# Rounding and subtracting the third query group one row tile later in a one-core attention and expert kernel

## The chip, the cores and the metric

The kernel runs on one core of a Trainium2 chip. The metric is the device time of one execution in microseconds (us). Five engines matter: TensorE (PE in the rows, with PEld for its weight loads), VectorE (DVE), ScalarE (ACT), GpSimd (POOL) and the engine that issues transfers (SP). Each works through its own instructions in order, and they wait for each other by semaphores.

## What is computed

The input is 32 batches of 375 rows of 192 numbers in float32. A scoring step keeps the best 262 rows of each batch. An attention layer with 12 heads of 16 columns follows, and then a layer of 8 experts of which each row takes two.

```
attn = einsum('bhnd,bhmd->bhnm', q, k)
attn = einsum('bhnm,hg->bgnm', attn, w_l) + b_l      # heads are mixed before the softmax
attn = softmax(attn)
attn = einsum('bhnm,hg->bgnm', attn, w_w) + b_w      # and after it
out  = einsum('bhnm,bhmd->bnhd', attn, v) @ w_proj + b_proj
h = x_kept + out
h = h + experts(layernorm(h))                         # top 2 of 8 by a router
```

## The kernel before, in words

The program has three stages: the choice of rows, a loop over the 32 batches with the attention and the router, and a loop over 138 tiles of the experts. The change is in the second stage.

In that stage a batch has 12 x 262 = 3144 rows of scores, cut into 25 **row tiles** of 128 (`RT`, the last has 72). Each engine has a function `body` that runs over the row tiles r = 0 to 24, and the stages of a row tile are laid out with lags. In row tile r:

- TensorE makes the scores of tile r (`scores`, L1012), transposes the probabilities of tile r - 3 (`turn`, L1021) and multiplies a head's probabilities with the values (`av`, L1035). Head h is done in two parts j = 0 and 1. Head 6 has its part 1 in row tile 20, head 7 its parts in tiles 21 and 22, head 8 in 23 and 24. `scores` of tile 0 of the next batch uses the same memory bank as tile 24, so it waits for the exponential of tile 24. An `av` waits until VectorE has added up the result two parts before, since its bank is used again.
- VectorE takes the row maxima (`row_max`, L1324), a reciprocal (L1329), adds up one part of a head (`accumulate`, L1348; one row tile after the `av`), and makes the low part of the probabilities of tile r - 3 (`p_lo_out`, L1335).
- ScalarE makes the high part of the probabilities of tile r - 3 (`p_hi_out`, L831), the exponential of tile r (`exp_out`, L824) and the scaling of tile r - 1 (`row_scale`, L804).

Numbers that go into the fast matmul are split into a rounded high part and a low part that is the difference. For the queries this is done in four groups g = 0 to 3 of three heads, in two halves j of 128 partitions each (the second low part has 64 rows). GpSimd multiplies the queries by the mixing weights (`q_scaled`, L623), ScalarE rounds a half (`q_hi`, L818), VectorE subtracts (`q_lo`, L1294). Groups 0 to 2 are made for the next batch during this batch. A table, `HALF_SLOTS` (L396), says in which row tile the rounding of a half stands on ScalarE; `halves` reads it, and VectorE's subtraction stands one row tile later:

```
for bb, g, j in halves(b, r, 0, nxt, this, prev):   # ScalarE, at the end of row tile r
    q_hi(bb, g, j)
for bb, g, j in halves(b, r, 1, nxt, this, prev):   # VectorE, after p_lo_out of row tile r
    q_lo(bb, g, j)
```

VectorE has further work at fixed row tiles, for the batch before: the router in tiles 18 to 22 (`route_out`, `route_rank`, `route_hot` in tile 20, `route_weights` in tile 22), the slots in tiles 23 and 24 (`slot_out`, `slot_pick`). ScalarE has a small exponential for the router (`soft2`, L848) in tile 21. GpSimd makes the normalized rows of the batch after the next (`hn_make`, L604) late in the batch, and then waits to send the slots (L670).

Of the kernel before, what the change touches and what calls it, by code (L numbers as in the profile page):

```python
# [50 lines left out]
def last_tile(h):  # L51

    return (KEEP * (h + 1) - 1) // 128
# [38 lines left out]
def build(nc, x, gamma, beta, tok_w, tok_b, w_qkv, b_qkv, w_l, b_l, w_w, b_w, w_proj, b_proj,  # L92
          router_wT, WgT, WuT, WdT, out, xs, who, n_rows):
    outer = ExitStack()
    with outer:
# [297 lines left out]

        HALF_SLOTS = {(0, 0): 11, (0, 1): 12, (1, 0): 15, (1, 1): 16, (2, 0): 19, (2, 1): 20, (3, 0): 2, (3, 1): 3}  # L396
        assert all(HALF_SLOTS[g, j] > last_tile(GH * g + GH - 1) for g in range(NG - 1) for j in range(2))

        def halves(b, r, behind, nxt, this, prev):

            return [(b + 1 if g < NG - 1 else b, g, j) for (g, j), at in HALF_SLOTS.items()
                    if at + behind == r and (nxt if g < NG - 1 else this and prev)]
# [1205 lines left out]
```

How the kernel before makes its waits and increments, by code:

```python
            def sync(self, apart=None):  # L327
                if apart is not None:
                    wait_apart(self.eng, self.sem, self.base + self.n, apart)
                else:
                    self.eng.wait_ge(self.sem, self.base + self.n)
# [8 lines left out]
        def wait_apart(eng, signal, value, passed):  # L340
            eng.wait_ge(signal, value)
            eng.sem_inc(passed, 1)
# [1 line left out]
        def wait(eng, signal, value):  # L345
            if not isinstance(value, int) or value > 0:
                eng.wait_ge(signal, value)
# [62 lines left out]
        @block.sync  # L411
# [22 lines left out]
                sp.dma_start(ww[p:p + D, j, :], w_w[:, hd].partition_broadcast(D)).then_inc(w_loaded, 16)  # L434
                sp.dma_start(bw[p:p + D, j:j + 1], b_w[hd:hd + 1].partition_broadcast(D)).then_inc(w_loaded, 16)
            for row in BL_ROWS:
                sp.dma_start(blr[row:row + 1, :], b_l.rearrange("(o h) -> o h", o=1)).then_inc(w_loaded, 16)
            sp.wait_ge(blank_ready, 1)
            for k in range(BLANKS):
                sp.dma_start(who.rearrange("(k p n) o -> k p n o", p=128, n=128)[k], nobody[:]).then_inc(ids_zeroed, 16)
# [12 lines left out]
            def store(b):  # L454
                sp.wait_ge(hres_ready, b + 1)
                sp.dma_start(out[bass.ds(b * KEEP, 2 * TILE), :].rearrange("(t p) w -> p t w", p=TILE), hres[:, 0:2, :]).then_inc(h_stored, 16)
                sp.dma_start(out[tok_rows(b, 2), :], hres[0:SIZES[2], 2, :]).then_inc(h_stored, 16)
                sp.wait_ge(n2_ready, b + 1)
```

## Time and profile before

| what | value |
|---|---|
| median of three runs | 3109.95 us (3105.68 to 3111.53) |
| the profiled execution's own time | 3109.37 us |
| its span, first to last instruction | 3107.6 us |
| TensorE busy over the span | 87% |
| VectorE, ScalarE, GpSimd busy | 66%, 57%, 55% |
| mean granted TensorE clock | 0.987 |

The span is what the trace covers; 1.8 us of the execution's own time lie around it. The busy shares are means over three stages with different limits, so that they don't tell what bounds one of them.

### The profile page before, as it was taken

The page shows a single profiled execution, that of the slowest core. Times are in us where ns is not written, and L with a number is a line of the kernel's source. Part 1 is how long each engine was busy: PE and PEld are TensorE (multiplying, and loading weights), DVE is VectorE, ACT ScalarE, POOL GpSimd, SP SyncE. Part 2 cuts the span into 40 slices and gives each one's busy share as a digit, 9 for nine tenths or more (in the row PEclk, how much of TensorE's full clock was granted, in tenths as well). Part 3 has the DMA queues.
Part 4 walks back from the last instruction along what each step waited for, and adds up shares of the span by engine and source line. Part 5 has one row for each costly group of instructions (what it writes and reads, how often), then busy time and mean ns, then how long its engine had stood idle before and what let it go on. Part 6 is the DMA issues. An engine that isn't in the chain of part 4 may idle for free.

```text
span 3107.6 us, 74198 instructions
## 1 busy us (share of the span) xinstructions
PE 2699.1 (87%) x19873; PEld 2547.9 (82%) x19874; DVE 2062.1 (66%) x6572; ACT 1779.1 (57%) x4780; POOL 1708.1 (55%) x1851
## 2 busy tenths in 40 slices
PE   0122999999999999999999999997499999999998
PEld 0111999999999999999999999997388888888887
DVE  6874788888888888888888888887433333333332
ACT  0122777777777777777777777775433333333333
POOL 1377466666665665665665665653244444444444
PEclk9999999999999999999999999999699999999999
DMA  3321000000000000000000000002622222222222
GB/s 105 75 66 35 7 18 14 14 17 14 14 17 14 14 17 14 14 17 14 14 17 14 15 18 13 16 13 66 187 37 38 35 37 37 35 36 37 36 35 32
DMA packets 129757, 98.73 MB, mean 32 GB/s; under 512 B 53677, under 2 KB 118858, under 8 KB 129594
## 3 DMA queue, kind: packets, MB, share of 16 engines
q0 software_dynamic: 42032, 41.71, 8.4%
q1 hardware_dynamic: 87690, 56.62, 6.8%
q8 instruction: 14, 0.23, 0.0%
q14 instruction: 21, 0.17, 0.0%
HBM read 58.94 MB, written 39.05 MB: 32 GB/s over the span
## 4 chain that ended last, share of the span: by engine, by line
PE 72%; DVE 12%; issue 6%; POOL 4%; SPq 3%; DMA 2%; ACT 1%; DVEq 1%; POOLq 0%; ACTq 0%
PE bank L1035 16%; PE bank L1150 16%; PE bank L1012 13%; PE bank L1166 9%; PE bank L1021 6%; PE bank L1159 3%; SPq L419 3%; PE bank L982 3%; POOL xs L577 3%; DVE p_lo L1335 2%; PE bank L1045 2%; DVE oT L1348 2%; DVE qh L1294 2%; PE bank L991 1%; DVE nmax L1324 1%
## 5 line engine op out<-in xcount | busy, mean ns | idle before, releaser
L1012 PE MATMUL bank<-kT,qh 128*128 (+1 forms) x4000 | 647.4, 292 | 60.6 <-ACT prob L824 54.9
L1035 PE MATMUL bank<-p_hi,vs 88*128 88x262 f32 x3456 | 672.0, 303 | 27.3 <-DVE oT L1348 25.9
L1012 PEld LDWEIGHTS bank<-kT,qh 128*128 128x128 f32 x4000 | 543.0, 188 | 68.4 <-issue 67.2
L831 ACT ACTIVATE p_hi<-bank 88x384 fp32r<-88x384 f32 (+1 forms) x800 | 382.0, 477 | 317.8 <-PE bank L1021 313.4
L1035 PEld LDWEIGHTS bank<-p_hi,vs 88*128 88x128 f32 x3456 | 489.7, 189 | 47.6 <-issue 34.0
L1324 DVE TENSOR_REDUCE nmax<-bank 128x1 f32<-128x262 f32 (+1 forms) x800 | 339.6, 425 | 197.3 <-PE bank L1012 171.7
L1150 PE MATMUL bank<-wgu,x_hi 128*128 x1242 | 465.0, 428 | 1.4 <-DVE x_lo L1540 1.4
L922 ACT ACTIVATE sg<-bank 128x256 f32<-128x256 f32 x414 | 159.2, 384 | 522.4 <-PE bank L1150 522.4
L824 ACT ACTIVATE prob<-bank,nmax 128x262 f32<-128x262 f32 (+1 forms) x800 | 379.4, 474 | 134.0 <-DVE nmax L1324 128.0
L1546 DVE TENSOR_TENSOR hh<-sg,bank 128x256 f32<-128x256 f32 x414 | 174.3, 421 | 402.9 <-ACT sg L922 402.9
L1335 DVE TENSOR_TENSOR p_lo<-bank,p_hi 88x384 fp32r<-88x384 f32 (+1 forms) x800 | 431.1, 539 | 2.7 <-ACT p_hi L831 2.6
L1035 PE MATMUL bank<-p_lo,vs 88*128 88x262 f32 x2304 | 404.8, 284 | 0.0
L804 ACT ACTIVATE prob<-prob,rz 128x262 f32<-128x262 f32 (+1 forms) x800 | 404.3, 505 | 0.4 <-DVE rz L1329 0.4
L726 POOL DMA_INDIRECT out<-yo,to_row x138 | 221.0, 1601 | 331.0 <-DVE yo L1553 296.6
L623 POOL TENSOR_TENSOR q_full<-qs,wl 128x786 f32<-128x786 f32 x256 | 381.3, 1510 | 33.3 <-DVE qh L1294 17.7
L670 POOL DMA_INDIRECT who<-who_out,slot_u x192 | 239.0, 1245 | 275.3 <-DVE idc L1437 215.2
L1021 PE MATMUL bank<-ident,prob 128*88 128x128 f32 x2400 | 388.4, 270 | 0.0
L1348 DVE SCALAR_TENSOR_TENSOR oT<-bank,ww,oT 128x262 f32<-128x262 f32 x704 | 330.5, 470 | 1.6 <-PE bank L1035 1.6
L1035 PEld LDWEIGHTS bank<-p_lo,vs 88*128 88x128 f32 x2304 | 331.3, 189 | 0.0
L1150 PE MATMUL bank<-wgu,x_lo 128*128 x828 | 329.2, 398 | 0.0
L1166 PE MATMUL bank<-wd,hT 128*128 x1656 | 291.7, 326 | 1.1 <-ACT hT L928 1.1
L1166 PEld LDWEIGHTS bank<-wd,hT 128*128 128x128 f32 x1656 | 276.1, 190 | 14.0 <-issue 1.4
(192 smaller groups left out, 4495.0 us busy)
## 6 DMA issues: line engine op xcount, KB each, us to landing
xe<-x SPq DMA_DIRECT2D x32, 281.2 KB
wgu<-WgT SPq DMA_DIRECT2D x8, 768.0 KB, 13.2
wgu<-WuT SPq DMA_DIRECT2D x8, 768.0 KB, 14.6
wd<-WdT SPq DMA_DIRECT2D x1, 4608.0 KB, 29.6
x_in<-xs SPq DMA_DIRECT2D x32, 133.4 KB
x_res<-xs SPq DMA_DIRECT2D x32, 132.0 KB
out<-hres SPq DMA_DIRECT2D x32, 132.0 KB
n_rows<-n SPq DMA_DIRECT2D x32, 132.0 KB
```

The costliest lines, as they stand in the source:

```text
L623: pool.tensor_tensor(q_full[:, g % 2, j, :].rearrange("p (h n) -> p h n", h=GH), qs[:, j, :].unsqueeze(1).to_broadcast([128, GH, KEEP]), w ...
L804: nc.scalar.activation(prob[0:n, r % P_RING, 0:KEEP], prob[0:n, r % P_RING, 0:KEEP], ACT.Copy, scale=rz[0:n, r:r + 1]).then_inc(prob_ready, 1)
L824: nc.scalar.activation(prob[0:n, r % P_RING, 0:KEEP], bank[r % 2][0:n, 0:KEEP], ACT.Exp, bias=nmax[0:n, r:r + 1], accum_out=zsum[0:n, r:r ...
L831: nc.scalar.activation(p_hi[:, :, 128 * r:128 * r + n], bank[2 + r % 2][0:TILE, 0:384].rearrange("p (t q) -> p t q", t=3)[:, :, 0:n], ACT. ...
L1012: ins = pe.matmul(bank[r % 2][0:n, 0:KEEP], qh[:, q, 128 * r:128 * r + n], kT[:, bass.ds((b & 1) * 4 * KEEP + k * KEEP, KEEP)], start=(i = ...
L1021: ins = pe.transpose(bank[2 + r % 2][0:TILE, 128 * t:128 * t + n], prob[0:n, r % P_RING, TILE * t:TILE * t + TILE], ident[0:n, 0:n])
L1035: ins = pe.matmul(bank[4 + j][:, 0:KEEP], vs[:, t, part], p[:, t, at], start=(n == 0 and t == 0), stop=(n == len(products) - 1 and t == 2))
L1150: ins = pe.matmul(bank[k][:, 0:2 * PF].rearrange("p (w f) -> p w f", w=2), xT, wgu[:, :, bass.ds(at * F + tile * E * F + k * PF, PF)], sta ...
L1166: ins = pe.matmul(bank[7][:, 0:C], hT[:, c, :], wd[:, bass.ds(at * (F // 128 * C) + c * C, C)], start=(c == 0), stop=(c == F // 128 - 1))
L1324: dve.tensor_reduce(nmax[0:n, r:r + 1], bank[r % 2][0:n, 0:KEEP], AX.X, ALU.max, negate=True).then_inc(max_done, 1)
L1335: dve.tensor_tensor(p_lo[:, :, at], bank[2 + r % 2][0:TILE, 0:384].rearrange("p (t q) -> p t q", t=3)[:, :, 0:n], p_hi[:, :, at].bitcast(F ...
L1348: ins = dve.scalar_tensor_tensor(out=oT[:, j, :], in0=bank[4 + j][:, 0:KEEP], scalar=ww[:, j, h:h + 1], in1=oT[:, j, :], op0=ALU.mult, op1 ...
```

## The change

The third query group (g = 2) has its two halves in row tiles 20 and 21 on ScalarE, where it had 19 and 20; VectorE's two subtractions follow from tiles 20 and 21 to 21 and 22. The number of instructions is the same on every engine, and the order on TensorE, GpSimd and SP too.

```
-        HALF_SLOTS = {(0, 0): 11, (0, 1): 12, (1, 0): 15, (1, 1): 16, (2, 0): 19, (2, 1): 20, (3, 0): 2, (3, 1): 3}
+        HALF_SLOTS = {(0, 0): 11, (0, 1): 12, (1, 0): 15, (1, 1): 16, (2, 0): 20, (2, 1): 21, (3, 0): 2, (3, 1): 3}
```

On VectorE, in the loop over the batches, row tile 20 ends as follows before. L1335 is `p_lo_out`, L1294 `q_lo`, L1404 to L1407 `route_hot`, and the last row is the row maximum of tile 21.

```order
L1335 TENSOR_TENSOR p_lo<-bank,p_hi 88x3x128
L1293 ISA
L1294 TENSOR_TENSOR qh<-q_full,qh 128x786
L331 REGISTER_ALU
L1404 TENSOR_TENSOR oh<-iota,ixf 88x24 x2
L331 REGISTER_ALU
L1406 TENSOR_TENSOR ohs<-oh 88x24
L331 REGISTER_ALU
L1407 TENSOR_TENSOR ohs<-ohs,valid 88x24
L331 REGISTER_ALU
L1323 REGISTER_ALU
L1324 TENSOR_REDUCE nmax<-bank 128x1
```

At the same place after the change, from the last operation of `route_hot` in tile 20 to the row maximum of tile 22.

```order
L1407 TENSOR_TENSOR ohs<-ohs,valid 88x24
L331 REGISTER_ALU
L1323 REGISTER_ALU
L1324 TENSOR_REDUCE nmax<-bank 128x1
L1329 RECIPROCAL rz<-zsum 128x1
L1343 REGISTER_ALU
L1348 SCALAR_TENSOR_TENSOR oT<-bank,ww,oT 128x262
L1335 TENSOR_TENSOR p_lo<-bank,p_hi 88x3x128
L1293 ISA
L1294 TENSOR_TENSOR qh<-q_full,qh 128x786
L1323 REGISTER_ALU
L1324 TENSOR_REDUCE nmax<-bank 128x1
```

The first half's subtraction has moved from ahead of `route_hot` in tile 20 to the end of tile 21, behind the maximum, the reciprocal, the accumulation and the low part of that tile. The second half's has moved in the same way from the end of tile 21 to the end of tile 22, ahead of `route_weights` (L1414 and on).

On ScalarE, in the same loop, the difference begins at the end of row tile 19. L831 is the high part, L824 the exponential, L804 the scaling, L818 `q_hi`, L848 `soft2`.

```order
 L824 ACTIVATE prob,zsum<-bank,nmax 128x262
 L804 ACTIVATE prob<-prob,rz 128x262
+L831 ACTIVATE p_hi<-bank 88x3x128
+L822 REGISTER_ALU
+L824 ACTIVATE prob,zsum<-bank,nmax 128x262
+L804 ACTIVATE prob<-prob,rz 128x262
 L816 ISA
 L818 ACTIVATE qh<-q_full 128x786
+L848 ACTIVATE ed<-dl 88x3
 L831 ACTIVATE p_hi<-bank 88x3x128
```

The first half's rounding now has tile 20's three operations ahead of it, and `soft2` of tile 21 behind it. The second half's stands behind tile 21's three operations.

## Rows read from the trace of the kernel before

**Rows 1.** The head of the profile's page.

```profile
span 3107.6 us, 74198 instructions
```

**Rows 2.** TensorE's waits, batches 1 to 30: us in total, times, longest us.

```profile
PE bank L1012 <- ACT prob L824: 46.0, 30, 1.5
PE bank L1035 <- DVE oT L1348: 25.9, 30, 0.9
```

**Rows 3.** TensorE's timeline, one batch, tiles 21 to 0: start us, us, [idle before <-releaser].

```profile
1043.72 0.76 PE L1012 MATMUL bank<-kT,qh 128*128 x5
...
1045.95 0.78 PE L1012 MATMUL bank<-kT,qh 128*128 x5
...
1047.91 0.60 PE L1035 MATMUL bank<-p_hi,vs 88*128 88x262 f32 x3 [0.86 <-DVE oT L1348]
...
1051.78 0.49 PE L1021 MATMUL bank<-ident,prob 128*88 128x128 f32 x3
1052.14 0.60 PE L1035 MATMUL bank<-p_hi,vs 88*128 88x262 f32 x3
...
1054.64 0.95 PE L1012 MATMUL bank<-kT,qh 128*128 x5 [1.54 <-ACT prob L824]
```

**Rows 4.** VectorE's timeline of the same batch, row tiles 18 to 24.

```profile
1039.17 0.43 DVE L1324 TENSOR_REDUCE nmax<-bank 128x1 f32<-128x262 f32 x1 [0.25 <-PE bank L1012]
...
1045.08 0.96 DVE L1294 TENSOR_TENSOR qh<-q_full,qh 128x786 fp32r<-128x786 f32 x1
1045.96 0.27 DVE L1404 TENSOR_TENSOR oh<-iota,ixf 88x24 f32<-88x24 f32 x2
...
1046.88 0.43 DVE L1324 TENSOR_REDUCE nmax<-bank 128x1 f32<-128x262 f32 x1 [0.22 <-PE bank L1012]
...
1047.30 0.47 DVE L1348 SCALAR_TENSOR_TENSOR oT<-bank,ww,oT 128x262 f32<-128x262 f32 x1
1047.69 0.54 DVE L1335 TENSOR_TENSOR p_lo<-bank,p_hi 88x384 fp32r<-88x384 f32 x1
1048.15 0.96 DVE L1294 TENSOR_TENSOR qh<-q_full,qh 64x786 fp32r<-64x786 f32 x1
1049.04 0.41 DVE L1324 TENSOR_REDUCE nmax<-bank 128x1 f32<-128x262 f32 x1
...
1050.30 0.19 DVE L1414 TENSOR_SCALAR ed<-ed 88x3 f32<-88x3 f32 x1
...
1051.11 0.43 DVE L1324 TENSOR_REDUCE nmax<-bank 128x1 f32<-128x262 f32 x1
...
1051.53 0.47 DVE L1348 SCALAR_TENSOR_TENSOR oT<-bank,ww,oT 128x262 f32<-128x262 f32 x1
...
1053.37 0.42 DVE L1324 TENSOR_REDUCE nmax<-bank 72x1 f32<-72x262 f32 x1 [0.23 <-DVE run L1428]
```

**Rows 5.** ScalarE's timeline of the same batch, row tiles 20 to 22.

```profile
1045.15 0.85 ACT L818 ACTIVATE qh<-q_full 128x786 fp32r<-128x786 f32 x1
...
1045.99 0.47 ACT L831 ACTIVATE p_hi<-bank 88x384 fp32r<-88x384 f32 x1
1047.35 0.48 ACT L824 ACTIVATE prob<-bank,nmax 128x262 f32<-128x262 f32 x1 [0.88 <-DVE nmax L1324]
...
1048.22 0.47 ACT L831 ACTIVATE p_hi<-bank 88x384 fp32r<-88x384 f32 x1
```

**Rows 6.** GpSimd's timeline of the same batch.

```profile
1043.83 6.64 POOL L604 TENSOR_SCALAR hn<-x_in 88x192 f32<-88x192 f32 x6 [0.30 <-POOL q_full L623]
1056.48 1.12 POOL L670 DMA_INDIRECT who<-who_out,slot_u  x1 [6.01 <-DVE idc L1437]
```

**Rows 7.** The same subtraction and its neighbours on GpSimd ahead of the loop (timelines).

```profile
282.17 4.66 POOL L604 TENSOR_SCALAR hn<-x_in 88x192 f32<-88x192 f32 x6 [4.42 <-DMA x_in<-xs]
...
302.42 2.23 POOL L623 TENSOR_TENSOR q_full<-qs,wl 128x786 f32<-128x786 f32 x1
303.38 2.10 DVE L1294 TENSOR_TENSOR qh<-q_full,qh 128x786 fp32r<-128x786 f32 x1
```

**Rows 8.** Line 1294 over the whole trace: duration ns min/median/max.

```profile
L1294 DVE TENSOR_TENSOR qh<-q_full,qh x256: 955/962/2269, 298.3 to 2109.1; 128x786 fp32r<-128x786 f32 x128
```

## The prediction, made before the changed kernel ran

> **What bounds the kernel now.** I read the page's head first: the span is 3107.6 us [rows 1], and only the loop over the batches is touched. Then TensorE's waits over batches 1 to 30, because TensorE is the busiest engine. Only two of them count, and each comes once a batch [rows 2]: the multiplication by the values (L1035) waits for VectorE's accumulation, 25.9 us in 30 times, and the scores (L1012) wait for ScalarE's exponential, 46.0 us in 30 times. Together that is 72 us, 2.3% of the span, and it is all that a better order could win here.
>
> TensorE's timeline of one batch says where they stand [rows 3]. The wait of 0.86 us is in row tile 22, before part 1 of head 7. The wait of 1.54 us is before the scores of tile 0 of the next batch, which need the exponential of tile 24.
>
> Then I asked whom those two are really waiting for, with VectorE's timeline of the same stretch [rows 4]. The reader is to see that its last wait for TensorE is at 1039.17, in tile 18. From there to the row maximum of tile 24 at 1053.37 it has no pause but the short ones between its own dependent operations. (The pause of 0.22 us before 1046.88 is put down to TensorE, but the scores that this maximum reads had ended at 1043.72 + 0.76 = 1044.48 [rows 3]; it is the sequel of `route_hot`, of the same size as the 0.23 us after `slot_out` in the last of [rows 4].) So VectorE runs behind, by 2.4 us at tile 21 and, with the scores of tile 22 done at 1045.95 + 0.78 = 1046.73, by 2.3 us at tile 22. **Until tile 18 TensorE sets the pace, from tile 18 to tile 24 VectorE does**, and the next batch starts when VectorE has got through tile 24's maximum and ScalarE through its exponential. Both waits of TensorE are the same lateness of VectorE, seen at two places.
>
> **The change, part by part.** Nothing is removed and nothing added. In 31 batches (the last one makes no next group) two subtractions on VectorE and two roundings on ScalarE move by one row tile.
>
> *VectorE.* I cut the stretch from 1045.08 to 1051.11 into pieces, from start to start [rows 4]:
>
> - first subtraction: 1045.96 - 1045.08 = 0.88
> - `route_hot`: 1046.88 - 1045.96 = 0.92
> - tile 21, maximum to low part: 1048.15 - 1046.88 = 1.27
> - second subtraction: 1049.04 - 1048.15 = 0.89
> - tile 22, maximum to low part: 1050.30 - 1049.04 = 1.26
> - `route_weights`: 1051.11 - 1050.30 = 0.81
>
> The sum is 6.03 us. The change orders them as `route_hot`, tile 21, first, tile 22, second, `route_weights`. The new starts are: `route_hot` 1045.08; maximum of tile 21 at 1046.00; first subtraction 1047.27; maximum of tile 22 at 1048.15; second subtraction 1049.41; `route_weights` 1050.30, as before. Maximum of tile 23 at 1051.11, as before, and tile 24 at 1053.37. This holds if no piece has to wait at its new time, which has to be gone through:
>
> - The maxima come 0.88 and 0.89 us earlier, and their scores are there 1.5 us (1044.48) and 1.4 us (1046.73) ahead of that. No wait.
> - The low part of tile 21 (for tile 18) stands 0.81 us behind the maximum (1047.69 - 1046.88), at 1046.81. Its high part is at 1045.99 on ScalarE and takes 0.47 [rows 5]: done at 1046.46, as ScalarE's order around it is the same but for which half is rounded. No wait.
> - The low part of tile 22 (for tile 19) comes at 1048.15 + 0.81 = 1048.96. On ScalarE the exponential of tile 21 starts 0.47 us after its maximum does (1047.35 - 1046.88), now at 1046.47; from it to the next high part are 0.87 us (1048.22 - 1047.35); in between now stands the second rounding, at most 0.84 us (1045.99 - 1045.15, with `soft2` in it) [rows 5]. High part at 1048.18, done at 1048.65: 0.31 us to spare. This is the thinnest of the margins.
> - The subtractions need their roundings: the first is done by 1046.00 (1045.15 + 0.85), 1.27 us ahead, the second starts at 1047.34 and is done by 1048.19, 1.2 us ahead.
>
> *TensorE.* Part 1 of head 7 starts 0.61 us after the start of the accumulation that it waits for (1047.91 - 1047.30). That accumulation moves to 1046.00 + 0.42 = 1046.42, so the multiplication may start at 1047.03, and TensorE is free at 1047.91 - 0.86 = 1047.05. **The wait of 0.86 us goes**, and TensorE runs 0.86 us ahead. Then it comes to part 1 of head 8 in tile 24: the transposes ahead of it, at 1051.78 before, end at 1050.92 + 0.49 = 1051.41. The accumulation of head 7, part 1, is behind the maximum of tile 23 and stays at 1051.53, so this multiplication can't start before 1051.53 + 0.61 = 1052.14, just where it started before. **The wait comes back two tiles later with about 0.7 us.** From there all is as before: exponential of tile 24, 1.54 us of waiting, scores of tile 0 at 1054.64. Gain per batch: 0.
>
> *Who else waits for the moved halves.* TensorE reads group 2 first in row tile 12 of the next batch, more than ten row tiles away. GpSimd's next use of that query buffer stands behind its work on the values, which waits for tiles 5 and 6 of the next batch. No DMA is issued by the moved steps, and no queue is passed. Cost 0. In batch 0 there is no router work, so the same 0 is taken there; an error would count once, not 30 times.
>
> *GpSimd beside VectorE.* This is the one cost that the replay does not hold. `hn_make` on GpSimd runs from 1043.83 for 6.64 us [rows 6], where the same six operations took 4.66 us alone [rows 7]; in those 6.64 us lie both subtractions, and they took 0.96 each [rows 4], the median of all 256 being 962 ns [rows 8]. So where the two meet now, GpSimd gives way, and has 6.01 us of idle time after it [rows 6]. But ahead of the loop a subtraction took 2.10 us beside `q_scaled` [rows 7]: GpSimd's operation ran from 302.42 to 304.65, and the subtraction ended 0.83 us after that. So VectorE can be the one that is held up. After the change the subtractions meet other operations of `hn_make` than before, at 1047.27 and 1049.41. The lower bound is 0 (the same six operations in the same loop cost VectorE nothing), the upper one 2.10 - 0.96 = 1.14 us for each of 62. I take 0, the nearest row being the same pair of instructions in the same loop.
>
> The Trainium skill has a rule on this that speaks against the change: by "SBUF — State Buffer", section "Who interferes with whom", a VectorE instruction with two inputs in SBUF contends with a GpSimd instruction that reads SBUF, and whichever issues first blocks the other until it has finished. The rows ahead of the loop agree with it; those in the loop agree only if the subtraction is the first to issue both times. By the rule alone, a subtraction that falls into a running `hn_make` operation waits for its end, and the sum would be that of the third rival below, not 0.
>
> **Sum.** 3107.6 us of span with 0 added, 3109.4 us by the execution's own time. That lies 0.6 us under the median of the three runs, so I forecast 3110.0.
>
> **The rivals.** About 0.2% (6.2 us, or 0.2 us a batch) is what a measurement of this kernel can tell from no change.
>
> 1. *Faster: the 0.86 us are kept.* For it: [rows 2] show the wait as TensorE's, and it does go from tile 22. It would give 25.9 us, 3084. Against it: it needs the exponential of tile 24 to come earlier, and that hangs on VectorE's 14.2 us without a wait (1039.17 to 1053.37), whose sum is unchanged. Chance 0.05.
> 2. *ScalarE's second rounding makes the high part of tile 19 late.* The margin is 0.31 us. What goes beyond it falls on VectorE, so on the end of the batch: if the rounding cost twice its 0.84 us there, 0.5 us x 31 = 16 us, 3126. All that could be done with it stands in rows, so 0.03.
> 3. *Slower: GpSimd holds VectorE up.* Without the stretching in tile 20, the fifth operation of `hn_make` would start near 1043.83 + 2 x (4.66 / 3) = 1046.94, a third of a microsecond before the first subtraction at 1047.27. If GpSimd then keeps its hold to the end of that operation (about 1.0 us, by 4.66 us for three pairs of a wide and a narrow one), VectorE waits some 0.65 us in each of 30 batches: 20 us, 3130. It decides from 0.2 us a batch on. For it: the 2.10 us of [rows 7]. Against it: in tiles 20 and 21 both meetings left VectorE at 0.96; and `route_hot`, which now stands at 1045.08 where the subtraction stood, will delay the operations of `hn_make` by some of that, so that the meeting may be another one. Chance 0.14, of which half is a shorter hold of 0.2 to 0.4 us a batch (3116 to 3122).
>
> **How the numbers follow.** No change has the remaining 0.78. Faster by over 0.2%: 0.05. Slower: 0.03 + 0.14, less the part of these that stays under 0.2 us a batch, 0.01, so 0.16; within 0.2%: 0.79. The range goes from 3104 (the forecast less the 6 us by which runs of one kernel scatter) to 3122, the end of the shorter holds; left out are rival 1 and the long holds, together 0.15.
>
> **What the profile after would show.** Right: VectorE's starts at 1046.00, 1047.27, 1048.15 and 1049.41 relative to the same batch; no idle time before L1324 in tiles 21 to 23; TensorE's wait of L1035 for L1348 still 30 times, but in tile 24 and of about 0.7 us (some 21 us in all instead of 25.9); the wait of L1012 for L824 unchanged at 46 us; the batches' period unchanged. Wrong: if that second wait shrinks, rival 1; if L1335 shows waits for L831, rival 2; if L1294's median rises above 962 ns or its durations split, rival 3.

## The result, and the profile after

The changed kernel took 3128.46 us (median of 5 runs, 3124.78 to 3133.46) against 3109.59 us before: a ratio of 1.0066, with a 95% interval of 1.0051 to 1.0081. It is slower by 0.66%. The profiled execution has a span of 3129.3 us, 21.7 us more than in [rows 1].

TensorE's waits first, over batches 1 to 30 as in [rows 2].

```profile
PE bank L1012 <- ACT prob L824: 46.2, 30, 1.6
PE bank L1035 <- DVE oT L1348: 21.6, 32, 0.7
```

TensorE waits *less* than before: 4 us less on L1035, the same on L1012. This is the row that was forecast. So the loss is not in the waits. VectorE's timeline at the end of batch 2 answers to [rows 4].

```profile
464.09 0.26 DVE L1404 TENSOR_TENSOR oh<-iota,ixf 88x24 f32<-88x24 f32 x2
...
465.17 0.43 DVE L1324 TENSOR_REDUCE nmax<-bank 128x1 f32<-128x262 f32 x1 [0.23 <-DVE ohs L1407]
...
466.44 0.96 DVE L1294 TENSOR_TENSOR qh<-q_full,qh 128x786 fp32r<-128x786 f32 x1
467.33 0.42 DVE L1324 TENSOR_REDUCE nmax<-bank 128x1 f32<-128x262 f32 x1
...
468.59 0.96 DVE L1294 TENSOR_TENSOR qh<-q_full,qh 64x786 fp32r<-64x786 f32 x1
469.48 0.15 DVE L1414 TENSOR_SCALAR ed<-ed 88x3 f32<-88x3 f32 x1
...
470.24 0.43 DVE L1324 TENSOR_REDUCE nmax<-bank 128x1 f32<-128x262 f32 x1
```

From `route_hot` to the maximum of tile 23 are 470.24 - 464.09 = 6.15 us, where the replay had 6.03. The pieces are in the forecast order, with no new pause (the 0.23 us behind `route_hot` was 0.22 in [rows 4]), and both subtractions take 0.96 us beside GpSimd. VectorE is 0.12 us later here, over 30 batches 2 to 4 us.

TensorE's timeline of the same place goes on into batch 3.

```profile
469.48 0.77 PE L1012 MATMUL bank<-kT,qh 128*72 x5
...
471.28 0.60 PE L1035 MATMUL bank<-p_hi,vs 88*128 88x262 f32 x3 [0.71 <-DVE oT L1348]
...
473.77 0.95 PE L1012 MATMUL bank<-kT,qh 128*128 x5 [1.52 <-ACT prob L824]
...
475.67 0.86 PE L1035 MATMUL bank<-p_hi,vs 88*128 88x262 f32 x3
476.33 1.29 PE L1012 MATMUL bank<-kT,qh 128*128 x5
477.42 0.84 PE L1021 MATMUL bank<-ident,prob 128*88 128x128 f32 x3
...
479.64 0.86 PE L1012 MATMUL bank<-kT,qh 128*128 x5
```

The wait of 0.71 us has moved to tile 24, and the wait of 1.52 us follows 2.5 us after it, from start to start of what was released. What comes next was in no rival: from 475.6 on TensorE's own instructions are slow. Five score multiplications take 1.29 us where they take 0.77, three transposes 0.84 where [rows 3] have 0.49, and at 479.64 they are fast again. The busy time and the granted clock of these stretches say why (the last three figures of a row are the granted clock, the DMA share and GB/s).

```profile
472.00:475.60 3.60, 2.08 (x17) 1.81 (x16) 2.89 (x15) 1.50 (x6) 0.00 (x0) 1.00 0.01 4
475.60:479.02 3.42, 3.42 (x18) 3.38 (x18) 1.87 (x6) 1.67 (x6) 2.78 (x3) 0.50 0.02 1
479.02:482.40 3.38, 3.38 (x33) 3.38 (x33) 2.20 (x7) 2.96 (x10) 2.73 (x3) 1.00 0.02 1
```

After the two waits the granted clock fell from 1.00 to 0.50, from 2.4 to 1.2 GHz, and TensorE issued 18 multiplications where the next stretch of about the same length has 33. The same view over whole batches, from the first maximum of one to that of the next, shows how often.

```profile
416.90:475.03 58.13, 55.74 (x469) 54.61 (x468) 48.87 (x157) 43.44 (x120) 35.88 (x36) 1.00 0.07 15
475.03:534.84 59.81, 57.37 (x467) 56.25 (x466) 48.90 (x157) 43.51 (x120) 35.24 (x36) 0.96 0.07 15
534.84:594.29 59.45, 57.10 (x471) 55.94 (x470) 48.92 (x157) 43.31 (x120) 35.18 (x36) 0.98 0.07 15
594.29:652.39 58.10, 55.70 (x469) 54.59 (x468) 48.88 (x157) 43.41 (x120) 35.51 (x36) 1.00 0.07 15
...
sum 1764.54, PE 1693.14 PEld 1659.45 DVE 1466.05 ACT 1302.21 POOL 1051.06; mean PE 56.44 PEld 55.32 DVE 48.87 ACT 43.41 POOL 35.04
```

Of the 30 rows 13 have a clock under 1.00, and they take 59.7 us in the mean; the other 17 take about 58.1. There are 13 slow stretches, one of them 6.8 us long and the others 3.4. In the kernel before all 30 rows have 1.00, 58.03 us a batch:

```profile
sum 1741.03, PE 1668.75 PEld 1638.95 DVE 1462.26 ACT 1300.74 POOL 1078.99; mean PE 55.63 PEld 54.63 DVE 48.74 ACT 43.36 POOL 35.97
```

So of the 23.5 us that the 30 batches lost, 13 x 1.66 = 21.6 are in the batches with a slowed clock (20 if the 0.1 us that every batch lost is taken off them first), and the rest is the 0.1 us a batch. It isn't one unlucky execution: the 5 runs of the changed kernel lie between 3124.8 and 3133.5 us, and all 59 runs of the kernel before, taken beside these and the later experiments, between 3104.2 and 3111.5.

### The profile page after: what moved, and what is told of

Same layout as the page of the kernel before. It is cut to its first block, busy times and chain, and to the rows that moved or that the text cites. A ratio compares the mean times of both kernels' runs of the same rounds, so it can differ in the third digit from the quotient of the medians.

```text
span 3129.3 us, 74198 instructions
## 1 busy us (share of the span) xinstructions
PE 2722.9 (87%) x19873; PEld 2567.8 (82%) x19874; DVE 2066.3 (66%) x6572; ACT 1780.2 (57%) x4780; POOL 1680.5 (54%) x1851
## 4 chain that ended last, share of the span: by engine, by line
PE 81%; DVE 5%; issue 4%; POOL 4%; SPq 3%; DMA 2%; ACT 1%; DVEq 0%; POOLq 0%; ACTq 0%
PE bank L1035 21%; PE bank L1012 16%; PE bank L1150 16%; PE bank L1166 9%; PE bank L1021 8%; PE bank L1159 3%; SPq L419 3%; POOL xs L577 3%; PE bank L982 2%; PE bank L1045 2%; PE bank L991 1%; PE bank L999 1%; PE bank L1140 1%; PE bank L1061 1%; DVE p_lo L1335 1%
## 5 line engine op out<-in xcount | busy, mean ns | idle before, releaser
L1012 PE MATMUL bank<-kT,qh 128*128 (+1 forms) x4000 | 653.7, 294 | 60.7 <-ACT prob L824 55.0
L1035 PE MATMUL bank<-p_hi,vs 88*128 88x262 f32 x3456 | 681.5, 306 | 26.2 <-DVE oT L1348 21.6
L1012 PEld LDWEIGHTS bank<-kT,qh 128*128 128x128 f32 x4000 | 549.3, 191 | 68.4 <-issue 67.4
L831 ACT ACTIVATE p_hi<-bank 88x384 fp32r<-88x384 f32 (+1 forms) x800 | 381.3, 477 | 357.7 <-PE bank L1021 354.0
L1035 PEld LDWEIGHTS bank<-p_hi,vs 88*128 88x128 f32 x3456 | 498.5, 193 | 50.5 <-issue 39.6
L824 ACT ACTIVATE prob<-bank,nmax 128x262 f32<-128x262 f32 (+1 forms) x800 | 378.6, 473 | 114.7 <-DVE nmax L1324 105.0
L1335 DVE TENSOR_TENSOR p_lo<-bank,p_hi 88x384 fp32r<-88x384 f32 (+1 forms) x800 | 431.6, 539 | 6.7 <-ACT p_hi L831 6.5
L1035 PE MATMUL bank<-p_lo,vs 88*128 88x262 f32 x2304 | 408.7, 286 | 0.0
L804 ACT ACTIVATE prob<-prob,rz 128x262 f32<-128x262 f32 (+1 forms) x800 | 404.4, 506 | 0.4 <-DVE rz L1329 0.4
L670 POOL DMA_INDIRECT who<-who_out,slot_u x192 | 232.2, 1209 | 297.7 <-DVE idc L1437 238.4
L1035 PEld LDWEIGHTS bank<-p_lo,vs 88*128 88x128 f32 x2304 | 335.6, 191 | 0.0
```

The source lines that it names most:

```text
L804: nc.scalar.activation(prob[0:n, r % P_RING, 0:KEEP], prob[0:n, r % P_RING, 0:KEEP], ACT.Copy, scale=rz[0:n, r:r + 1]).then_inc(prob_ready, 1)
L824: nc.scalar.activation(prob[0:n, r % P_RING, 0:KEEP], bank[r % 2][0:n, 0:KEEP], ACT.Exp, bias=nmax[0:n, r:r + 1], accum_out=zsum[0:n, r:r ...
L831: nc.scalar.activation(p_hi[:, :, 128 * r:128 * r + n], bank[2 + r % 2][0:TILE, 0:384].rearrange("p (t q) -> p t q", t=3)[:, :, 0:n], ACT. ...
L1012: ins = pe.matmul(bank[r % 2][0:n, 0:KEEP], qh[:, q, 128 * r:128 * r + n], kT[:, bass.ds((b & 1) * 4 * KEEP + k * KEEP, KEEP)], start=(i = ...
L1035: ins = pe.matmul(bank[4 + j][:, 0:KEEP], vs[:, t, part], p[:, t, at], start=(n == 0 and t == 0), stop=(n == len(products) - 1 and t == 2))
L1335: dve.tensor_tensor(p_lo[:, :, at], bank[2 + r % 2][0:TILE, 0:384].rearrange("p (t q) -> p t q", t=3)[:, :, 0:n], p_hi[:, :, at].bitcast(F ...
```

## The experiments

Theory A: the clock falls because the two waits of TensorE now stand close to each other. Rival B: GpSimd holds VectorE up and the clock is a by-product. Rival C: it is one of the two waits by itself, at its new time.

### Work put into the shorter wait

```
+for again in range(2 if r == RT - 1 else 1):        # scores: tile 24 twice, the same values
     for i, (q, k) in enumerate(products):
         ins = pe.matmul(...)
```

On the changed kernel: 

> The changed kernel, with TensorE making the scores of row tile 24 twice (five more multiplications, some 0.6 us, which write the same values), so that its wait of 0.71 us ahead of head 8's second part is nearly filled with work. VectorE's maximum of tile 24 comes 2.2 us after these scores, so nothing later moves. Theory A (the granted clock falls because two waits of TensorE now stand within 4 us of each other): no stretch at half clock within the batches, mean clock back to 0.987, 3109 to 3114 us. Rival B (VectorE is held up by GpSimd, and the clock is a by-product): 3126 to 3130 us, as the changed kernel. Rival C (the clock falls because of the second wait alone, moved in time): stretches at half clock stay, 3128 us.

On the kernel before, as a control: 

> The kernel before, with the same second pass over the scores of row tile 24. The longer work takes from the wait of 1.54 us ahead of the next batch, which shrinks to about 1.0 us. A, B and C all say 3107 to 3112 us: the added work is free by itself, and it is no cure for anything here. Over 3118 us would say that the added work costs time, and fill_first would have to be read against that.

Measured: 3110.39 us, ratio 1.0010 (1.0000 to 1.0019), and for the control 3104.60 us, ratio 0.9995 (0.9986 to 1.0005). The waits of the first:

```profile
PE bank L1013 <- ACT prob L824: 46.5, 31, 1.5
PE bank L1036 <- DVE oT L1349: 0.3, 2, 0.2
```

**More work on TensorE took some 17 us off the changed kernel** (by the ratios, 1.0066 and 1.0010). VectorE's instructions are the same, so B falls. The wait of 1.5 us is still there in every batch and 26 of the 30 run at full clock, so C falls as the cause of the whole loss. But "no stretch at half clock" was too strong, and C isn't quite dead: four neighbouring batches are under 1.00, from three slow stretches, and each of these came around a wait of 1.54 us with no other wait of TensorE over 0.15 us in the 9 us before it. The second of them:

```profile
940.79 0.88 PE L1013 MATMUL bank<-kT,qh 128*128 x5 [1.54 <-ACT prob L824]
942.54:945.95 3.41, 3.41 (x18) 3.36 (x17) 1.97 (x6) 1.73 (x6) 2.71 (x3) 0.50 0.02 1
```

So the longer wait alone can bring the clock down; with the shorter one near it, it did so more often. The control says that the work itself is about free.

### Work put into the longer wait

```
+for again in range(2 if (h, j) == (8, 1) else 1):   # av: head 8's second part twice
     for n, (part, p) in enumerate(products):
```

> The changed kernel, with head 8's second part multiplied twice (six more multiplications, some 0.7 us), so that the wait of 1.54 us ahead of the next batch shrinks to about 0.8 us and the wait of 0.71 us in tile 24 stays. Theory A: fewer or no stretches at half clock, 3109 to 3116 us. Rival B: 3126 to 3130 us. If it is the wait of 0.71 us by itself, at its new place, that makes the clock fall: 3128 us.

Measured: 3109.37 us, ratio 1.0009 (1.0000 to 1.0019). The longer wait is halved and the shorter one stands where it stood after the change:

```profile
PE bank L1012 <- ACT prob L824: 23.9, 30, 0.8
PE bank L1036 <- DVE oT L1349: 21.6, 32, 0.7
```

Two of 30 batches are under 1.00, from one slow stretch across their border. So the shorter wait in tile 24 doesn't do it either. Most slow stretches of the changed kernel need both waits at their full length: with 0.6 to 0.7 us of one filled with work, the 13 become three or one.

### One half alone

```
-(2, 0): 20, (2, 1): 21          # in HALF_SLOTS, against the changed kernel
+(2, 0): 19, (2, 1): 21
```

> Only the second half of the third group moves, by one row tile (tiles 19 and 21). The first half's subtraction stands ahead of the routing work of tile 20 again, so TensorE's wait of 0.86 us is back in tile 22, and there is none in tile 24. Theory A: no stretch at half clock, 3107 to 3113 us. Rival B (the meeting with GpSimd costs): the second half meets GpSimd as in the changed kernel, so half the loss or more, 3119 to 3128 us.

Measured: 3142.63 us, ratio 1.0112 (1.0095 to 1.0129), outside what either theory gave, and slower than the whole change. VectorE's timeline shows a wait that neither kernel has at this place:

```profile
587.00 0.55 DVE L1335 TENSOR_TENSOR p_lo<-bank,p_hi 88x384 fp32r<-88x384 f32 x1 [0.45 <-ACT p_hi L831]
587.47 0.96 DVE L1294 TENSOR_TENSOR qh<-q_full,qh 64x786 fp32r<-64x786 f32 x1
```

This is the second rival, on which the whole change had 0.31 us to spare. With the first half back in tile 20 the exponential of tile 21 is as late as before, and the second rounding behind it makes the high part late: 0.45 us a batch. That lateness brings TensorE a third wait, in tile 24:

```profile
585.44 0.61 PE L1035 MATMUL bank<-p_hi,vs 88*128 88x262 f32 x3 [0.86 <-DVE oT L1348]
...
590.16 0.60 PE L1035 MATMUL bank<-p_hi,vs 88*128 88x262 f32 x3 [0.41 <-DVE oT L1348]
592.66 0.91 PE L1012 MATMUL bank<-kT,qh 128*128 x5 [1.54 <-ACT prob L824]
```

The wait in tile 22 is back as expected, but the expectation had no wait in tile 24, and 14 of 30 batches are under 1.00. The expectation failed at ScalarE; with a wait in tile 24, the slow batches fit A here too.

### The distance between the waits

```
+slots = {**HALF_SLOTS, (2, 0): 20, (2, 1): 20} if behind else HALF_SLOTS   # kernel before; VectorE: both in tile 21
```

> ScalarE as in the kernel before; on VectorE both subtractions of the third group stand in row tile 21 (20 and 21 before, 21 and 22 after the change). By the same replay VectorE's row tile 23 starts as before, and TensorE's shorter wait lands in tile 23, some 0.9 us long and about 3 us ahead of the longer one, between the kernel before (5 us ahead) and the changed one (1 us ahead). Theory A: 3107 to 3113 us if 3 us between the two waits is far enough, about 3128 us with stretches at half clock if it isn't. Rival B: as the changed kernel, 3126 us or more, since the subtractions have left tile 20.

Measured: 3116.35 us, ratio 1.0028 (1.0017 to 1.0040), between the two. TensorE's waits at the end of batch 6:

```profile
704.14 0.63 PE L1036 MATMUL bank<-p_hi,vs 88*128 88x262 f32 x3 [0.91 <-DVE oT L1349]
...
708.78 0.89 PE L1013 MATMUL bank<-kT,qh 128*128 x5 [1.53 <-ACT prob L825]
```

From start to start of what was released the two are 4.6 us apart. Before they were 6.7 us apart (1047.91 to 1054.64 [rows 3]) and 0 of 30 batches slowed down; here 5 of 30; after the change, at 2.5 us, 13. These are counts of one traced execution each, and the next experiment has another count at 2.5 us, so they show a direction and no law.

### GpSimd's two-input product beside the subtractions

```
+if nxt2:
+    hn_make(b + 2)
 if nxt:
     q_scaled(b + 1, 3)
-if nxt2:
-    hn_make(b + 2)
```

On the changed kernel: 

> The changed kernel, with GpSimd's last two steps swapped: it normalizes rows first and multiplies the fourth query group after that, so that VectorE's moved subtractions meet an operation with two inputs in SBUF of 1.5 us. It measures the third rival by itself. If GpSimd keeps its hold as ahead of the loop, a subtraction takes up to 2.1 us instead of 0.96, VectorE is later by 0.5 to 1.2 us a batch, and the time is 3140 to 3165 us. If GpSimd gives way as beside the normalization, 3126 to 3131 us.

On the kernel before: 

> The kernel before, with nothing but GpSimd's last two steps swapped. The router's difference loses 0.6 us; the second subtraction of the third group, near 1047.5 us of the batch shown, falls into GpSimd's product and takes 0.3 to 1.1 us longer. TensorE's shorter wait stays in tile 22, so no stretch at half clock by theory A. Sum between 0.6 us gained and 0.5 us lost a batch: 3090 to 3122 us; near 3140 us, as scaled_last, would say that the clock falls for another reason than the place of the wait.

Measured: 3144.85 us, ratio 1.0122 (1.0105 to 1.0139), and 3109.96 us, ratio 1.0008 (0.9998 to 1.0018). The first time lies in the forecast band for the wrong reason. VectorE's groups of the first, over batches 1 to 30:

```profile
L1294 DVE TENSOR_TENSOR qh<-q_full,qh 128x786 fp32r<-128x786 f32 x120 | 125.4, 1045 | 0.0
...
L1396 DVE TENSOR_TENSOR dl<-mx 88x3 f32<-88x3 f32 x30 | 6.1, 202 | 0.0
```

and the same line of the kernel before:

```profile
L1396 DVE TENSOR_TENSOR dl<-mx 88x3 f32<-88x3 f32 x30 | 23.2, 774 | 0.0
```

The subtraction of 128 rows of group 2 does get longer, to 1.30 us (the mean over four groups rises from 963 to 1045 ns). But the router's difference of three columns, which had run beside GpSimd's product, fell from 774 to 202 ns. So VectorE's stretch from tile 18 to tile 24 is *shorter* than before, by 0.25 us in the median, and the span is 35 us longer all the same: 28 of its 30 batches are under 1.00, and the mean clock is 0.971. (Seven of the 28 are no longer than before: a slow stretch that begins inside the last wait counts in two rows. The other 21 take 59.1 to 60.4 us.) Half of its slow stretches are 6.8 us long, such as this one:

```profile
1004.19:1011.01 6.82, 6.16 (x28) 6.08 (x29) 3.79 (x14) 2.50 (x8) 3.41 (x4) 0.50 0.01 0
```

Its two waits, 0.77 and 1.53 us, are 2.5 us apart, as after the change. With the same swap on the kernel before, no batch is under 1.00: there the shorter waits stand in tiles 22 and 23. This fits A well: the sum of TensorE's waits per batch is about the same in both, 2.3 and 2.5 us, and what differs is their place.

### The third group out of VectorE's busy stretch

```
-(2, 0): 20, (2, 1): 21, (3, 0): 2, (3, 1): 3
+(2, 0): 2, (2, 1): 3, (3, 0): 7, (3, 1): 8      # next_batch; `halves` now makes g = 2 in the batch that uses it
+(2, 0): 0, (2, 1): 2, (3, 0): 4, (3, 1): 6      # early_tiles
```

First: 

> The third group's halves leave the end of the batch: they are rounded in row tiles 2 and 3 of the batch that uses them (its tile 12 is the first to need them), and the fourth group's in tiles 7 and 8. If VectorE's work from tile 18 to tile 24 is what the batch waits for (theory A and the forecast alike), that stretch loses 0.88 + 0.89 = 1.77 us, TensorE's waits at the end of a batch shrink by as much, and 30 batches give 53 us: 3050 to 3065 us, with no stretch at half clock. If the lateness has another origin (rival B: GpSimd), 3100 to 3112 us.

Measured: 3103.94 us, ratio 0.9989 (0.9980 to 0.9999). Most of the gain went into a new wait:

```profile
PE bank L991 <- DVE hres L1365: 32.4, 30, 1.1
PE bank L1012 <- ACT prob L824: 24.1, 30, 0.8
PE bank L1035 <- DVE oT L1348: 0.3, 2, 0.2
```

The end of the batch is relieved as forecast: L1035's wait is gone and L1012's is halved. But the last subtraction of the fourth group (g = 3) now stands in tile 9 on VectorE, ahead of the sum (L1365) that TensorE's value product (L991) waits for.

Then: 

> As next_batch, with the halves of groups three and four rounded in row tiles 0, 2, 4 and 6 of the batch that uses them, so that VectorE subtracts in tiles 1, 3, 5 and 7, where it waited for TensorE, and not in tile 9 ahead of the sum that TensorE's value product waits for. If next_batch lost its gain to that new wait (1.08 us in each of 30 batches), it goes: 32 us less than next_batch, 3066 to 3080 us, with one wait of about 0.8 us at the end of a batch and no stretch at half clock. If the gain was lost elsewhere, 3095 to 3106 us.

Measured: 3055.95 us, ratio 0.9836 (0.9819 to 0.9852), 10 us better than the band: next_batch had lost more than the 32 us that showed as this wait. With the swap of GpSimd's steps on top: 

> As early_tiles, with GpSimd's last two steps swapped as in scaled_last. There the small difference of the router (line 1396, three columns) took 0.17 us in place of 0.77, because GpSimd's product of 1.5 us no longer ran beside it. If GpSimd's hold on VectorE costs 0.6 us a batch in the stretch that bounds it, TensorE's last wait shrinks by 0.3 to 0.6 us: 9 to 18 us below early_tiles. If the product now meets the router's other small operations and costs the same there, no change against early_tiles (within 6 us).

Measured: 3050.86 us, ratio 0.9821 (0.9805 to 0.9838). That is 5 us under early_tiles, within the "no change" that was allowed; the swap is worth little there. TensorE's waits in early_tiles:

```profile
PE bank L1012 <- ACT prob L824: 23.5, 30, 0.8
PE bank L1035 <- DVE oT L1348: 3.3, 20, 0.2
```

With the swap the last wait did not shrink, as the expectation had it, but grew, and where the 5 us come from was not followed:

```profile
PE bank L1012 <- ACT prob L824: 33.5, 30, 1.4
```

In early_tiles no wait of L991 is left, no batch is under 1.00, and a batch takes 56.3 us where it took 58.0: 1.7 us, nearly the 1.77 us of the two subtractions. Both versions beat the two kernels.

## Why the prediction was wrong

- **What bounds the kernel** was right. VectorE sets the pace from tile 18 to tile 24: taking its two subtractions out of there gave 1.7 us a batch (early_tiles).
- **The replay of VectorE** was right to 0.12 us in 6.03, and **the replay of ScalarE** too: the margin of 0.31 us held. The sign that was named for rival 2, L1335 waiting for L831, does show in the trace after (14 times, 3.7 us in all), but only in the slow stretches or within 1 us of their ends, so it follows from the clock. How thin the margin was shows in second_half, where it was gone.
- **TensorE's waits** came as forecast: one gone from tile 22, back in tile 24 with 0.71 us, the other unchanged.
- **The step that failed** is the sentence behind that: "From there all is as before", gain 0. It priced a moved wait by its length alone and took TensorE's speed after it as given. The clock's row on the page is 9 in every slice of the loop before, and I read this as a constant, not as something that the spacing of the waits can change. (The row is 9 in every slice of the loop after the change too: its digit is too coarse for a loss of 1%.) The term that was left out measured about 20 us, 13 times 1.66 us less the 0.1 us that every batch lost. The fills show it to be the cause: with one of the two waits filled, the changed order takes 3109 to 3110 us.
- **GpSimd beside VectorE**, the slower rival, named nearly the time that came (3130 us), but by chance, since its mechanism did not happen: both subtractions stayed at 0.96 us. What did get longer is the router's small work, which now meets `hn_make`. The groups after, over batches 1 to 30, where both lines had 179 ns before:

```profile
L1407 DVE TENSOR_TENSOR ohs<-ohs,valid 88x24 f32<-88x24 f32 x30 | 8.7, 289 | 1.0
...
L1406 DVE TENSOR_TENSOR ohs<-oh 88x24 f32<-88x24 f32 x30 | 6.3, 210 | 1.0
```

  That is 0.14 us a batch; L1414 got shorter by 0.04 us (195 to 153 ns), which leaves the 0.1 us that shows in the undisturbed batches. That GpSimd causes it fits with line 1396, but no run took GpSimd away from just these two lines.
- The Trainium skill's page "TensorE: Matmul & The Clock Gate", Part 1, says that the clock is gated by how busy TensorE has been recently. The runs agree as far as they go, and it is the rule that I should have weighed: it speaks against a change that brings two waits close together.

**What stays open**: why 13 batches slow down and 17 with the same two waits don't, and why scaled_last, with waits of nearly the same lengths and the same distance, has 28. The order of the slow batches does not look like an accident: in the first 16 of the changed kernel's trace they come two by two, with two fast ones between (slow stretches at 476 and 534, 711 and 769, 947 and 1005, 1182 and 1240 us), and a slowed batch makes all later waits 1.7 us later. So a rival is left that no run tests: the moment at which a wait comes may count beside its length and its neighbours. Nothing was run that moves only that moment.

## What to carry to other kernels

Before a wait of TensorE is moved, look what other wait it comes to stand beside: two waits of 0.9 and 1.5 us cost only their length while they were 6.7 us apart; with 0.7 and 1.5 us, 2.5 us apart, 13 of 30 batches took 1.7 us more. A wait that moves without shrinking is no gain; find the engine that is late (here VectorE, tiles 18 to 24) and take work out of its stretch into one where it waits, which gave 1.6% here. And where a wait can't be shortened, harmless work in it can be cheaper than idleness: here it took the changed kernel from 3128 to 3110 us.

## What the runs showed of the hardware

- The granted clock fell to one half for 3.4 us (once 6.8) around two waits of 0.7 and 1.5 us, with 1.0 us of work between them, 13 times in 30 batches; none of the waits was longer than 1.6 us. In fill_first it fell three times around a single wait of 1.54 us.
- A VectorE operation on three columns took 774 ns beside a GpSimd product with two inputs in SBUF and 202 ns when that product came later, in the mean of 30.
- VectorE's subtraction of 128 rows, started 0.26 us after a GpSimd step with one tensor input, took 0.96 us, and the GpSimd step gave way (1.71 us instead of 0.57; 6.64 us for the six instead of 4.66). Started into a running two-input product, it was the subtraction that waited (1.30 us in scaled_last, 2.10 us ahead of the loop).
